# Relative-position scores from folded per-head tables, stored in head pairs and fetched as whole tiles

## The diff under test

- The projection by Wq is moved from the queries to the position table. `a` steps compute the table's 588 positions times Wr in two halves of 294 columns; `h` steps multiply them per head by Wq, once for the whole kernel. The result G has 128 rows for every head and position. An `r` step then multiplies the raw normalized queries (`qTf`) by G, contracting over 128 rows instead of 64, in two matmuls of 432 columns.
- The normalized tokens sum to zero over the 128 channels. The last channel is replaced by 1 and its weights are subtracted from those of the others (`wt`); the freed row carries the biases ub and vb. The steps that computed ub's part (`ub` on TensorE, VectorE, SyncE) and the split of Wq (`ws`) are gone, with the load of `wq`.
- Scores of two neighbouring heads are interleaved, element by element, in keys, score tiles and stored rows. Stored rows are 1,792 words apart, and a tile is fetched in one transfer of 128 partitions, 16 fetches in all. A tile waits for its own fetch, not for the group's.
- `xq`, `RZ` and others have memory of their own, so that the feed-forward part waits for the `r` steps of group 2 only; those of group 3 use PSUM banks 2 and 3 alone. The jobs `j` have two PSUM banks instead of six. All five orders of steps are new (their lists are left out here).

```diff
 UROW = UH * WIN
+STEP = 1792
+BASE = P * STEP + 2048
...
         hinv = sb("hinv", [P, T])
         hdq = sb("hdq", [P, T])
-        with nc.sbuf_tensor("wqh", [P, NH * DK], F32R) as wqh, nc.sbuf_tensor("wql", [P, NH * DK], F32R) as wql:
+        xq = sb("xq", [P, GT, D], BF16)
+        RF = sb("RF", [P, 3 * 1024])
+        with nc.sbuf_tensor("G", [P, NH * RPOS], F32) as G_, nc.sbuf_tensor("RZ", [P, SLOTS * UROW + 3 * GT * P], F32) as RZ:
             pass
 
-        RF = sb("RF", [P, 3 * 1024])
-        with nc.sbuf_tensor("hr", [P, PAIRS * RPOS], F32) as hr_, nc.sbuf_tensor("hqs", [P, 2 * (PAIRS // 2) * 512], F32) as hqs_, \
-                nc.sbuf_tensor("RZ", [P, EHR * 512 + ECH * D], F32) as RZ:
-            pass
...
         values = outV[:, :].rearrange("p (k b m) -> p k b m", b=B, m=D)
-        hr = view(hr_[:, :], RPOS)
-        hqs = hqs_[:, :].rearrange("p (u k s a) -> p u k s a", u=2, s=NBLK, a=P)
+        G = G_[:, :].rearrange("p (k c h) -> p k c h", c=RPOS, h=2)
         pos = view(RZ[:, 0:SLOTS * UROW], UROW)
         pT = RT[:, :].rearrange("p (s k a) -> p s k a", s=2, a=P)
...
         at[0] = 0
-        wr, wqT, wq = cut(RS, 1024), view(cut(RS, 1024), D), cut(RS, 1024)
-        table = cut(RS, RPOS)
+        wqU = view(cut(RS, 1024), D)
+        wr, wqT = RF[:, 0:1024], view(RF[:, 1024:2048], D)
         at[0] = RING // 2 * NJ
...
 
-        JOB_HR, JOB_HK, JOB_A, JOB_HV, JOBS = 0, 16, 24, 40, 48
-        JBANKS = 6
+        JOB_HK, JOB_A, JOB_HV, JOBS = 0, 8, 24, 32
...
-            hi, lo = (a[:, :, J * n:J * n + J] for a in (kh, kl))
-            return hi, lo, view(ps[:, j % JBANKS, 0:BJ], J)
+            hi, lo = (a[:, :, 0:NJ].rearrange("p b (k j h) -> p b k j h", j=J, h=2)[:, :, n // 2, :, n % 2] for a in (kh, kl))
+            return hi, lo, view(ps[:, 4 + j % JBANKS, 0:BJ], J)
...
 
+        def s_pairs(t):
+            return s_tile(t).rearrange("p (k j h) -> p k j h", j=J, h=2)
+
...
-        pairs_of = numbered("h", "r")
+            return s_tile(t).rearrange("p (k j h) -> p k h j", j=J, h=2)
+
+        def by_head(a, t):
+            return a[:, t % SR, :].rearrange("p (k h) -> p k h", h=2)
+
+
...
-        pair_bank = lambda step, i: 2 * (pairs_of[step] % 2) + i
+        late = lambda step: step[0] == "r" and step[1][0] == GROUPS - 1
+        pair_bank = lambda step, i: 2 + i if late(step) else 2 * (pairs_of[step] % 2) + i
+        last_h = max(k for s, k in pairs_of.items() if s[0] == "h") + 1
+        last_r = lambda g: max(pairs_of["r", (g, u, s)] for u in range(UNITS) for s in range(NBLK)) + 1
+
+        half_cols = lambda half: slice(RHALF * half, RHALF * half + RHALF)
...
+            return G[:, k, half_cols(half), i], ps[:, pair_bank(("h", n), i), 0:RHALF]
 
         def r_out(n, i):
 
             k = units["r", n]
-            return (view(pos[:, k % SLOTS, :], WIN)[:, i::2, :], view(ps[:, pair_bank(("r", n), i), 0:UH // 2 * WIN], WIN))
+            return pos[:, k % SLOTS, UROW // 2 * i:UROW // 2 * i + UROW // 2], ps[:, pair_bank(("r", n), i), 0:UROW // 2]
 
         e1_bank = lambda g, k: 2 + (k % 2 if g >= GX else 0)
...
                     k = units["r", n]
                     sp.wait_ge(pos_even, pairs_of["r", n] + 1)
                     sp.wait_ge(pos_odd, pairs_of["r", n] + 1)
-                    sp.dma_start(posd[NBLK * g + s][:, UROW * u:UROW * u + UROW], pos[:, k % SLOTS, :]).then_inc(pos_out[k % SLOTS], 16)
+                    rows = bass.AP(posd.tensor, posd.offset + B * g * BASE + 2 + BLK * s * STEP + UROW * u, [[BASE, B], [STEP + 2, BLK], [1, UROW]])
...
 
                 def ri_step(n):
-                    g, s = n
-                    for u in range(UNITS):
-                        k = units["r", (g, u, s)]
-                        sp.wait_ge(pos_out[k % SLOTS], 16 * (k // SLOTS + 1))
+                    g, b = n
+                    t = GT * g + b
+                    if b == 0:
+                        for k in sorted(units["r", (g, u, q)] for u in range(UNITS) for q in range(NBLK))[-SLOTS:]:
+                            sp.wait_ge(pos_out[k % SLOTS], 16 * (k // SLOTS + 1))
                     if n == (0, 0):
-                        sp.wait_ge(wq_lo, 1)
+                        sp.wait_ge(act_job, acts[JOBS])
+                        sp.wait_ge(dve_job, dves[JOBS])
                     if n == (1, 0):
-                        for b in range(B):
-                            sp.wait_ge(vo_out[b], 16)
+                        for b_ in range(B):
+                            sp.wait_ge(vo_out[b_], 16)
                     if g >= 2:
-                        sp.wait_ge(pt_done, 3 * GT * (g - 1))
-                    block = posd[NBLK * g + s]
-                    for b in range(B):
-                        skewed = bass.AP(block.tensor, block.offset + b * BLK * UNITS * UROW + BLK - 1, [[UNITS * UROW - 1, BLK], [WIN, NH], [1, J]])
-                        sp.dma_start(s_heads(GT * g + b)[BLK * s:BLK * s + BLK], skewed).then_inc(in_pos[g], 16)
+                        sp.wait_ge(pt_done, 3 * (t - RING + 1))
+                    skewed = bass.AP(posd.tensor, posd.offset + t * BASE + 2 + 2 * (BLK - 1), [[STEP, P], [2 * WIN, PAIRS], [1, 2 * J]])
+                    sp.dma_start(view(s_tile(t), 2 * J), skewed).then_inc(in_pos[t % RING], 16)
 
                 def late_step(_):
...
 
                 def nm_step(t):
                     pool.wait_ge(sm_fac, t + 1)
-                    nc.gpsimd.tensor_tensor(s_heads(t), s_heads(t), wide(fac, t), ALU.mult).then_inc(sm_norm, 1)
+                    nc.gpsimd.tensor_tensor(s_pairs(t), s_pairs(t), wide(fac, t), ALU.mult).then_inc(sm_norm, 1)
 
...
 
-                def ws_step(_):
-                    act.wait_ge(in_wq, 16)
-                    nc.scalar.copy(wqh[:, :], wq).then_inc(wq_hi, 1)
+                def wt_step(_):
+
+                    act.wait_ge(wu_done, 1)
+                    nc.scalar.copy(wqT[:, :, 0:D - 1], wqU[:, :, 0:D - 1]).then_inc(wv_done, 1)
...
                     act.wait_ge(full6, use6["q", g] + 1)
+                    if g == 1:
+                        act.wait_ge(act_job, acts[JOBS])
+                        act.wait_ge(dve_job, dves[JOBS])
+                    if g >= 2:
...
+                    if (b, k) == (1, 0):
+                        act.wait_ge(pos_done, last_h)
                     nc.scalar.copy(vo[0:J, b % 2, same_half(2 * k), :], view(ps[0:J, 6, :], D)).then_inc(out6, 1)
 
+                def a_step(k):
...
-                        last = nc.vector.tensor_scalar(qtok[:, t % GT, :], x[:, t, :], mean_of(t), rstd0[:, t:t + 1], ALU.subtract, ALU.mult)
+                        last = nc.vector.tensor_scalar(qtok[:, t % GT, 0:D - 1], x[:, t, 0:D - 1], mean_of(t), rstd0[:, t:t + 1], ALU.subtract, ALU.mult)
                     last.then_inc(q_done, 1)
...
+                def wt_step(_):
+
+                    dve.wait_ge(in_wqT, 16)
+                    nc.vector.tensor_tensor(wqU[:, :, 0:D - 1], wqT[:, :, 0:D - 1], wqT[:, :, D - 1:D].to_broadcast([P, PAIRS, D - 1]),
+                                            ALU.subtract).then_inc(wu_done, 1)
+                    dve.wait_ge(in_small, 16 * 4)
+                    nc.vector.tensor_copy(wqU[:, :, D - 1:D], ub.unsqueeze(1).to_broadcast([P, PAIRS, 1])).then_inc(wu_done, 1)
...
+                    nc.vector.tensor_copy(*a_out(k, 1)).then_inc(pos_odd, 1)
 
                 def h_step(n):
                     dve.wait_ge(pos_done, pairs_of["h", n] + 1)
-                    if pairs_of["h", n] == 0:
-                        dve.wait_ge(in_small, 16 * 3)
-                    place, bank = h_out(n, 1)
-                    nc.vector.tensor_scalar(place, bank, vb[:, 0:1], None, ALU.add).then_inc(pos_odd, 1)
...
                 def c_step(t):
-                    if t % GT == 0:
-                        dve.wait_ge(in_pos[t // GT], 16 * B * NBLK)
...
-                    dve.wait_ge(full7, use7["ub", 0] + 1)
-                    nc.vector.tensor_copy(urem[0:NH, 0, :], ps[0:NH, 7, 0:BJ]).then_inc(out7, 1)
-                    dve.wait_ge(out7, use7["ub", 0] + 1)
-                    nc.vector.tensor_copy(uparts[0:NH, 0, :], urem[0:NH, 0, :]).then_inc(u_done, 1)
-                    dve.wait_ge(u_done, 1)
-                    link(nc.vector.tensor_tensor(urem[0:NH, 1, :], urem[0:NH, 0, :], uparts[0:NH, 0, :], ALU.subtract))
-                    nc.vector.tensor_copy(uparts[0:NH, 1, :], urem[0:NH, 1, :]).then_inc(u_done, 1)
-                    dve.wait_ge(u_done, 2)
-                    link(nc.vector.tensor_tensor(urem[0:NH, 0, :], urem[0:NH, 1, :], uparts[0:NH, 1, :], ALU.subtract))
-                    nc.vector.tensor_copy(uparts[0:NH, 2, :], urem[0:NH, 0, :]).then_inc(u_done, 1)
+                    dve.wait_ge(in_mask, 16 * 2)
...
                     s = tiles(g)
                     if g == 0:
-                        dve.wait_ge(pos_done, len(pairs_of))
                         dve.wait_ge(full7, use7["v", (B - 1, 1)] + 1)
...
```

(176 more changed lines are left out.)

141 lines of the change are left out of this document (67 added, 74 removed).

## The computation

```python
def _layernorm(x, axis=-1, eps=1e-05):
    m = jnp.mean(x, axis=axis, keepdims=True)
    v = jnp.var(x, axis=axis, keepdims=True)
    return (x - m) / jnp.sqrt(v + eps)
...
        rpos = jnp.arange(Lq - 1, -Lk, -1).astype(jnp.float32)
        head_r = (_pos_emb(rpos) @ Wr).reshape(-1, D_V, N_HEADS)
        hq = (q @ Wq).reshape(Bq, Lq, D_K, N_HEADS)
        hk = (k @ Wk).reshape(Bq, Lk, D_K, N_HEADS)
        hv = (v @ Wv).reshape(Bq, Lk, D_V, N_HEADS)
        attn = jnp.einsum('bidn,bjdn->bijn', hq, hk)
        idx = Lq - 1 - jnp.arange(Lq)[:, None] + jnp.arange(Lk)[None, :]
        b_full = jnp.einsum('bidn,jdn->bijn', hq, head_r)
        attn = attn + jnp.take_along_axis(b_full, idx[None, :, :, None], axis=2)
        attn = attn + jnp.einsum('bjdn,d->bjn', hk, ub_w)[:, None, :, :]
        d_full = jnp.einsum('jdn,d->jn', head_r, vb_w)
        attn = attn + d_full[idx][None]
        attn = attn / jnp.sqrt(jnp.asarray(D_MODEL, attn.dtype))
        attn = jnp.where(attn_mask[..., None], -INF, attn)
        attn = jax.nn.softmax(attn, axis=2)
        out = jnp.einsum('bijn,bjdn->bidn', attn, hv)
        hw = jax.nn.sigmoid(q @ head_w)
        out = out * hw[:, :, None, :]
        out = out.reshape(Bq, Lq, D_V * N_HEADS) @ Wo + residual
...
    x = x + _L0_xattn_ref(_layernorm(x, axis=-1), ctx_1024, ctx_1024, mask_BxSxS2_bf0, ...)
    x = x + _L0_ffn_ref(_layernorm(x, axis=-1), ...)   
    x = x + _L1_xattn_ref(_layernorm(x, axis=-1), ctx_1024, ctx_1024)
    x = x + _L1_ffn_ref(_layernorm(x, axis=-1), ...)   
```

## Where the time went without the edit

| | before |
|---|---|
| time, median of 3 | 394.01 us (391.11 to 395.56) |
| profiled execution | 391.17 us, its span 389.4 us |
| TensorE busy | 350.3 us (90%), mean granted clock 0.984 |
| VectorE busy | 293.3 us (75%) |
| ScalarE, GpSimd busy | 211.9 us (54%), 120.7 us (31%) |
| chain that ended last | PE 51%, DVE 23%, DMA 9%, SyncE's queue 8% |
| stores of position scores | 32 of 432 KB, 5.0 us from issue to landing |
| fetches of position scores | 64 of 154 KB, 5.6 us from issue to landing |

### Profiler output for the unedited kernel

One profiled execution on the slowest core, in us unless ns is written; L12 is line 12 of the kernel. 1 busy time (PEld: TensorE's weight loads), 2 busy tenths in 40 slices (PEclk: granted clock), 3 DMA queues, 4 the chain that ended last, 5 costly groups with the idle time before them and its releaser, 6 DMA issues.

```text
span 389.4 us, 7472 instructions
## 1 busy us (share of the span) xinstructions
PE 350.3 (90%) x2626; PEld 284.2 (73%) x2626; DVE 293.3 (75%) x877; ACT 211.9 (54%) x381; POOL 120.7 (31%) x93
## 2 busy tenths in 40 slices
PE   8799989598998999979697799999989899999995
PEld 7465878476767788757376477888869687998895
DVE  1778658679675889889978989899977897655433
ACT  2372444235524464465946569786785358674431
POOL 0322000025344384617475345745102400103000
PEclk9999999999999999999779999999999999999998
DMA  7900099999996299369900000000000000000000
GB/s 261 348 23 1 14 364 197 195 325 289 165 243 271 83 170 257 117 255 197 135 1 3 0 0 3 3 0 2 1 29 2 1 0 29 2 2 28 3 0 27
DMA packets 53618, 39.33 MB, mean 101 GB/s; under 512 B 36295, under 2 KB 46927, under 8 KB 53326
## 3 DMA queue, kind: packets, MB, share of 16 engines
q1 hardware_dynamic: 51940, 36.66, 40.0%
q10 hardware_dynamic: 1642, 2.21, 1.7%
HBM read 21.10 MB, written 17.73 MB: 100 GB/s over the span
## 4 chain that ended last, share of the span: by engine, by line
PE 51%; DVE 23%; DMA 9%; SPq 8%; issue 3%; ACT 2%; POOL 1%; DVEq 0%; ACTq 0%
PE ps L1336 12%; PE ps L1209 7%; PE ps L1142 4%; DMA vo_scratch<-RS 3%; SPq L445 3%; DMA outV<-in_wffn 3%; PE ps L1319 3%; PE ps L1320 3%; PE ps L1321 3%; DVE x L1010 3%; DVE sm L860 2%; SPq L399 2%; PE ps L1193 2%; DVE RF L745 2%; PE ps L1170 2%
## 5 line engine op out<-in xcount | busy, mean ns | idle before, releaser
L1336 PEld LDWEIGHTS ps<-RE 128*128 128x128 f32 x512 | 60.6, 192 | 5.2 <-ACT RE L710 1.7
L1336 PE MATMUL ps<-RE 128*128 128x128 f32 x512 | 62.3, 276 | 2.0 <-DVE x L1010 2.0
L710 ACT ACTIVATE RE<-ps,RL 128x512 f32<-128x512 f32 x64 | 43.7, 687 | 33.8 <-PE ps L1321 33.1
L504 POOL TENSOR_TENSOR RS<-RS,mx 128x1232 f32<-128x1232 f32 x16 | 35.9, 2249 | 84.1 <-DVE mx L855 84.0
L1010 DVE SCALAR_TENSOR_TENSOR x<-ps,RL,x 128x128 f32<-128x128 f32 x128 | 35.9, 344 | 19.1 <-PE ps L1336 18.6
L508 POOL TENSOR_TENSOR RS<-RS,fac 128x1232 f32<-128x1232 f32 x16 | 36.0, 2252 | 34.4 <-DVE fac L865 34.2
L1209 PE MATMUL ps<-outV,RT 128*128 128x128 f32 (+1 forms) x320 | 39.0, 277 | 3.6 <-DVE x L949 1.3
L1209 PEld LDWEIGHTS ps<-outV,RT 128*128 128x128 f32 (+1 forms) x320 | 37.2, 192 | 5.6 <-issue 4.1
L1142 PE MATMUL ps<-hr,hqs 64*128 64x108 f32 x512 | 33.6, 278 | 2.5 <-DVE RZ L807 2.0
L818 DVE TENSOR_TENSOR RS<-ps,RS 128x512 f32<-128x512 f32 (+1 forms) x48 | 27.2, 582 | 10.9 <-ACT hw L600 6.4
L1142 PEld LDWEIGHTS ps<-hr,hqs 64*128 64x128 f32 x512 | 30.6, 187 | 5.2 <-ACT RZ L594 2.3
(11 more groups left out here) (164 smaller groups left out, 734.6 us busy)
## 6 DMA issues: line engine op xcount, KB each, us to landing
pos_scratch<-RZ SPq DMA_DIRECT2D x32, 432.0 KB, 5.0
RS<-pos_scratch SPq DMA_DIRECT2D x64, 154.0 KB, 5.6
vo_scratch<-RS SPq DMA_DIRECT2D x4, 616.0 KB
outV<-vo_scratch SPq DMA_DIRECT2D x4, 576.0 KB, 5.5
RE<-in_ew SPq DMA_DIRECT2D x2, 1024.0 KB, 6.3
x<-in_x SPq DMA_DIRECT2D x4, 256.0 KB, 9.8
out<-x SPq DMA_DIRECT2D x4, 256.0 KB, 2.2
outV<-in_wffn SPq DMA_DIRECT2D x1, 768.0 KB, 12.4
```

The costliest lines, as they stand in the source:

```text
L504: nc.gpsimd.tensor_tensor(s_heads(t), s_heads(t), wide(mx, t), ALU.subtract).then_inc(sm_sub, 1)
L710: nc.scalar.activation(ehT[:, j % EHR, :], ps[:, e1_bank(g, k), :], ACT.Silu, bias=eb1[:, k:k + 1]).then_inc(eh_done, 1)
L1336: last = nc.tensor.matmul(ps[:, e2_bank(g, e), D * k:D * k + D], ehT[:, (2 * j + i) % EHR, P * k:P * k + P], ew2[:, 2 * e + i, :], start=( ...
```

## Expected

The prediction took TensorE to bound the kernel, busy 350 of 389 us. About 11 us less idle and lost speed against 2.5 us more work gave some 8.5 us less: 385.5 us, range 374 to 398.

## Measured

The kernel now needs 13.8% more time.

| | before | after |
|---|---|---|
| time, median | 394.78 us (391.11 to 397.75) | 448.11 us (447.22 to 448.73) |
| ratio | | 1.138, 95% interval 1.130 to 1.147 |
| span of the profiled execution | 389.4 us | 446.9 us |
| TensorE busy, mean granted clock | 350.3 us, 0.984 | 365.5 us, 0.912 |
| TensorE not busy (span less busy) | 39.1 us | 81.4 us |

The kernel became 13.8% slower. The first fence is from the page after: granted clock and DMA share in forty slices, the chain of waits, and groups with their idle time and its releaser.

The account below looks back on a forecast made before the run.

Parts of the forecast that it names:

- TensorE's work grows by 2.5 us: On TensorE: h steps shrink, r steps grow, ub matmuls go: -10.8 + 17.6 - 4.3, some 2.5 us more.
- VectorE's smaller copies: On VectorE: h evacuations fall from 746 ns to an estimated 450 ns, 5 us less, ub steps' copies on top.
- 11 us less idle time and lost clock: On TensorE: fewer fetches, earlier softmax and filler between 160 and 200 us save about 11 us of idle and lost speed.
- The rival that was named, a longer front: TensorE waits 10 us more at the front, extra r work unpaid: about 401 us; chance of slower 0.18.

## Review

### Why the prediction was wrong

The prediction was 385.5 us and faster; the kernel took 448.1 us.

**The main cause** is a line that the prediction did not cost: the store of the position scores. Its destination changed from 128 rows to 4 batches x 32 rows, so a transfer kept only a quarter of the DMA engines busy (share 0.26, 98 GB/s, against 399 GB/s before), and a store of 442 KB took 4.5 us instead of 1.1. With that outermost size alone turned from 4 to 32, by swapping batch and position in the order of the rows, and everything else of the change kept, the kernel took 384.9 us instead of 448.1. With size 4 alone put into the kernel before, with 64 words of padding behind each batch, that kernel rose from 394.0 to 482.1 us. With size 8, in four transfers for each unit of scores, the changed kernel took 398.1 us, and with four transfers of 32 rows each 386.9 us.

**How 63 us come about.** The two profiled executions with size 4 and 32 have the same 2,194 matmul records and spans of 446.9 and 384.0 us. TensorE's time without work (span less busy) is 81.4 us with size 4 and 31.5 us with size 32, a difference of 49.9 us. Its busy time is 365.5 against 352.5 us, 13.0 us more for the same instructions, at a mean granted clock of 0.912 against 0.973. From 186 to 193 us TensorE had no work and its clock was granted at 0.50, the lower of its two levels, 1.2 GHz, and it was still at 0.50 for the first 5 us of work after that:

```profile
193.00:198.00 5.00, 4.62 (x13) 3.15 (x14) 2.86 (x10) 0.18 (x1) 1.26 (x2) 0.50 0.26 95
198.00:201.00 3.00, 3.00 (x27) 2.93 (x26) 2.57 (x8) 0.18 (x1) 0.00 (x0) 0.92 0.02 7
```

These are windows after the longest stall, with the clock behind the five busy times. With size 4 TensorE was busy for 46.3 us in stretches at 0.50, with size 32 for 16.3 us. If that work took twice as long as at full clock, the difference is worth 15 us (an estimate), near the 13.0 measured. A long wait so cost twice here, once as idle time and once as slower work around it. The stores occupy four slots that ScalarE and VectorE want back, and the first fetch of a group waits until all of the group's stores have landed.

**TensorE's work grows by 2.5 us: right.** Measured with size 32: 352.5 against 350.3 us. An `h` step was put at 0.72 us and took 0.70. An `r` step was put at 1.55 us; it took 1.65 where an `h` step follows it, and 1.48 in a run of five steps (20 records in 7.42 us). That the totals agree so closely is in part luck: the profile before has 8.2 us of busy time at a clock of 0.50, the one with size 32 has 16.3.

**VectorE's smaller copies: right in size.** A copy was put at 450 ns and took 460, so the sixteen take 7.4 us instead of 11.8. VectorE in all was busy 3.4 us less (289.9 after, 293.3 before), where 5 us and more were expected.

**11 us less idle time and lost clock: this step failed.** The step counted what the 16 fetches in place of 64, the earlier softmax and the later `r` steps would save, and put the cost of the rewritten store at nothing, without a reason: it never asked how many DMA engines the store would keep. In the kernel as changed TensorE idles 42 us more, not less. With size 32 the mechanism is there: the first softmax reduction starts at 73.0 us instead of 83.3, SyncE's queue, which was 8% of the chain that ended last, is 0% of it, and TensorE has 7.6 us less idle time (39.1 to 31.5). From 160 to 200 us it was then busy 34.1 of 40 us at full clock, against 33.0 at 0.87 before; with size 4 it was 23.7 at 0.79. But the lost clock did not come back. It moved to other places, as this stretch with size 32 shows:

```profile
206.90:213.70 6.80, 4.97 (x22) 4.47 (x23) 5.54 (x11) 2.81 (x6) 3.52 (x4) 0.50 0.00 0
```

The mean clock was 0.973 there, within what seven executions of the kernel before had (0.967 to 0.987). So 384.9 us with size 32 lies close to the forecast of 385.5, but it does not confirm the forecast's parts: the spans of the two profiled executions differ by 5.4 us and the medians by 9.1, as the execution profiled before was one of the fastest.

**The rival that was named, a longer front (the stage before the first softmax), 401 us: wrong cause.** It blamed the jobs with two PSUM banks, the fetch that waits for all eight `r` steps of a group, and strided reads in VectorE's reductions. With size 32 the first softmax comes 10 us earlier, not later. The reductions of 1,232 elements take 1,428 ns, as before (1,430), and TensorE was busy 20.0 of the 20 us from 40 to 60, with size 4 as with 32. TensorE's waits before the content scores rose from 4.4 to 9.2 us with size 32, and how much of that is the later fetch was not tried. The rival's own terms, 10 us of waiting and 2.5 us of work on 394.0, also add up to 406.5 us and not to 401. The way to the slower side was the store's pattern, which the diff showed.

**Shares and sizes.** The shares of 0.26, 0.48 and 0.91 to 1.04 for the sizes 4, 8 and 32 are close to 4, 8 and 16 engines of sixteen. The Trainium skill, page "DMA: Bandwidth & Descriptors", section "Rules for kernel authors", says that an outermost dimension below 16 confines a transfer to at most that many engines, and to put one of a multiple of 16 outermost. The measured shares agree. By that rule the 36 us of stores become 144 us, an estimate.

### What to carry to other kernels

When a diff rewrites the access pattern of a transfer, read its outermost size before anything else, and price the transfer at engines times the rate of one engine in the profile (here 24 GB/s, though four transfers of 32 rows got only 16). Then sum the transfers of the stage. Here 32 stores of 4.5 us are 144 us; with size 32 the whole stretch from the first store's issue (32 us) to the last fetches (about 195 us) is 163 us and holds fetches and value transfers too, so that with size 4 little room is left, whatever TensorE does. A DMA share that stands still near 0.25 or 0.5 while somebody waits for DMA is the sign. A different order of the rows, batch and position swapped, cured it here with no instruction or transfer added.

### What the runs showed of the hardware that was not expected

- In windows of stores alone, or nearly, a transfer with the outermost size 4 ran at 0.26 of the DMA engines and 96 to 104 GB/s, size 8 at 0.48 and 180 GB/s. Size 32 used them all: 399 GB/s with one transfer of 128 rows. At sizes 4 and 8 one engine moved 23 to 25 GB/s.
- All engines busy is not yet the full rate. With the same rows in four transfers of 32 the share was 0.91 and the rate 236 GB/s, some 16 GB/s an engine. With size 8, also in transfers of 32 rows, an engine moved 23 GB/s. What makes the difference was not tried.
- Rows that begin 8 bytes off cost nothing that shows: 399 GB/s with all engines, as with aligned rows in the kernel before, and at four engines 23.6 GB/s an engine, against 104 / (16 x 0.26) = 25.0 with aligned rows in the kernel before with size 4, within the rounding of the share and the spread of the windows.
- The same matmuls took 13 us more busy time when long waits stood between them, with 46 us of it at the lower clock level instead of 16.
